# A graph network's norm between two attention layers: from its own step into the next projection

## The diff under test

The columns of wz2 are centred once, late in the first pass: their sums over the 256 rows come from a matmul with ones, and VectorE subtracts 1/256 of them. A product of the raw sum with centred columns equals the product of the centred sum with the raw columns. The transposes then take the raw X, wait for the sum alone, and the inverse deviation is the scale of the two copies out of the product. The moments are kept for all 25 blocks. One VectorE instruction makes all shifts, and ScalarE normalises the 25 blocks of X after the last copy, before its work in pass L2a.

```diff
+            def centre_columns(t):
+                if t in (413, 414):
+                    k = t - 413
+                    dve.wait_ge(columns_summed.sem, 1)
+                    vec.scalar_tensor_tensor(wz2[:, k, :], PS[6][:, 0:ZW], -1.0 / D, wz2[:, k, :], ALU.mult, ALU.add)\
+                        .then_inc(columns_centred.sem, 1)
...
                 else:
-                    writer = {"L1": "L0", "L2a": "L1"}[stage]
-                    dve.wait_ge(input_ready.sem, input_ready.at(writer, BLOCKS))
+                    ready = norms_of["gat"]
+                    dve.wait_ge(ready["summed"].sem, ready["summed"].at("gat", BLOCKS))
+                    dve.wait_ge(ready["rstd"].sem, ready["rstd"].at("gat", BLOCKS))
+                    vec.scalar_tensor_tensor(gat_variance[:], gat_moments[:, :, 0], -1.0, gat_rstd[:], ALU.mult, ALU.mult)\
+                        .then_inc(gat_shifted.sem, 1)
...
-            gat_edges("L1", [(0, gat_sum), (3, shift("gat")), (0, statistics("gat", x_block)),
-                             (1, free_variance("gat", input_ready, "L1")), (0, mean_variance("gat"))])
+            gat_edges("L1", [(0, gat_sum), (0, statistics("gat", x_block)), (0, mean_variance("gat")), (1, add_eps("gat"))])
...
+            def column_sums(t):
+                if t == 409:
+                    pe.wait_ge(tables_v.sem, 17)
+                    pe.wait_ge(weights_v.sem, 30)
+                    for k in range(KC):
+                        last = mm(PS[6][:, 0:ZW], ones[:], wz2[:, k, :], start=k == 0, stop=k == KC - 1)
+                    last.then_inc(columns_summed.sem, 1)
...
-            gat_edges("L1", [(0, turned_block("L1", X, input_ready)), (2, projection("L1", inT, in_copied, wz2, ZW))], 6)
+            pe.wait_ge(columns_centred.sem, KC)
+            gat_edges("L1", [(2, projection("L1", inT, in_copied, wz2, ZW)),
+                             (0, turned_block("L1", X, norms_of["gat"]["summed"]))], 3)
...
-                    sc.activation(at_block(by_head(tabD, h), b), bank[:, tabs + h:cols], ACT.Copy)
-                    sc.activation(at_block(Y, b)[:, 0:tabs + h], bank[:, 0:tabs + h], ACT.Copy).then_inc(projection_copied.sem, 1)
+                    gain = 1.0
+                    if layer == "L1":
+                        sig = norms_of["gat"]["rstd"]
+                        act.wait_ge(sig.sem, sig.at("gat", b + 1))
+                        gain = rstd_at("gat", b, v)
+                    sc.activation(at_block(by_head(tabD, h), b), bank[:, tabs + h:cols], ACT.Copy, scale=gain)
+                    sc.activation(at_block(Y, b)[:, 0:tabs + h], bank[:, 0:tabs + h], ACT.Copy, scale=gain)\
+                        .then_inc(projection_copied.sem, 1)
...
-            finish(slots(0, EARLY, [(0, applied("gat", input_ready)), (2, copied_input("L1", by(projected, "L1"))), (4, copy_out("L1", ZW, D))]))
-            finish(slots(EARLY, BLOCKS, [(0, applied("gat", input_ready)), (2, copied_input("L1", by(projected, "L1"))), (4, copy_out("L1", ZW, D))]))
+            outs = [(3, copy_out("L1", ZW, D)), (0, copied_input("L1", by(projected, "L1")))]
+            finish(slots(0, EARLY, outs))
+            finish(slots(EARLY, BLOCKS, outs))
+            act.wait_ge(gat_shifted.sem, 1)
+            for b in range(BLOCKS):
+                sc.activation(at_block(X, b), at_block(X, b), ACT.Identity, bias=variance_at("gat", b, 0),
+                              scale=rstd_at("gat", b, 0)).then_inc(kept.sem, 1)
             gat_edges("L2a")
```

More of the change, by code:

```diff
@@ L233, in build @@
         minus_half = sb("minus_half", [P, 1])
+        gat_moments = sb("gat_moments", [P, BLOCKS, 2])
+        gat_variance, gat_rstd = sb("gat_variance", [P, BLOCKS]), sb("gat_rstd", [P, BLOCKS])
         BLOCK_SHIFT = P.bit_length() - 1
@@ L332, in at_block, with moments_at, variance_at, rstd_at @@
             return buf[:, bass.ds(b, 1), :].rearrange("p o c -> p (o c)")
+        def moments_at(name, b, v):
+            return gat_moments[:, b, :] if name == "gat" else moments[:, NORM_PLACE[name] + v, :]
+        def variance_at(name, b, v):
+            i = b if name == "gat" else NORM_PLACE[name] + v
+            return (gat_variance if name == "gat" else variance)[:, i:i + 1]
+        def rstd_at(name, b, v):
+            i = b if name == "gat" else NORM_PLACE[name] + v
+            return (gat_rstd if name == "gat" else rstd)[:, i:i + 1]
         def by_head(table, heads):
@@ L423, in build @@
         loop_added = signal("loop_added", each_of(("L2a", "L2b"), BLOCKS))
-        input_ready = signal("input_ready", each_of(["L0", "L1"], BLOCKS))
+        input_ready = signal("input_ready", each_of(["L0"], BLOCKS))
         in_turned = signal("in_turned", each_of(TURNS, BLOCKS))
@@ L442, in build @@
                                   ("summed", "stats", "moments", "variance", "rstd")}
-                if name in ("gat", "self"):
+                if name == "self":
                     norms_of[name]["shift"] = signal(f"{name}_shift", {name: BLOCKS})
@@ L446, in build @@
                     norms_of[name]["centred"] = signal(f"{name}_centred", {name: BLOCKS})
-        kept = signal("kept", each_of(("L0", "L2b", "L3"), BLOCKS))
+        kept = signal("kept", each_of(("L0", "L1", "L2b", "L3"), BLOCKS))
+        gat_shifted = signal("gat_shifted", {"L2a": 1})
+        columns_summed = signal("columns_summed", {"L0": 1})
+        columns_centred = signal("columns_centred", {"L0": KC})
         TABLES = {"L0": 1, "L1": 1, "L2a": 1, "L2b": 1, "L3": 1}
@@ L519, in work @@
                 def work(b, v, r):
-                    i = NORM_PLACE[name] + v
                     pool.wait_ge(sig["variance"].sem, sig["variance"].at(name, b + 1))
-                    nc.gpsimd.tensor_tensor(rstd[:, i:i + 1], variance[:, i:i + 1], minus_half[:], ALU.pow)\
+                    nc.gpsimd.tensor_tensor(rstd_at(name, b, v), variance_at(name, b, v), minus_half[:], ALU.pow)\
                         .then_inc(sig["rstd"].sem, 1)
@@ L969, in sum_edges @@
                     group_breaks(t)
+                    centre_columns(t)
                     weight_tables(t)
@@ L1032, in gat_edges @@
                     dve.wait_ge(in_turned.sem, in_turned.at(before_it, BLOCKS))
-                else:
-                    writer = {"L1": "L0", "L2a": "L1"}[stage]
-                    dve.wait_ge(input_ready.sem, input_ready.at(writer, BLOCKS))
+                elif stage == "L1":
+                    dve.wait_ge(input_ready.sem, input_ready.at("L0", BLOCKS))
+                else:
+                    ready = norms_of["gat"]
[3 more added lines that the diff above has]
+                        .then_inc(gat_shifted.sem, 1)
                 vec.memset(ACC[:], 0.0).then_inc(sums_zeroed.sem, 1)
@@ L1302, in work @@
                 def work(b, v, r):
-                    i = NORM_PLACE[name] + v
                     dve.wait_ge(sig["stats"].sem, sig["stats"].at(name, b + 1))
                     dve.sem_inc(wait_carried.sem, 1)
-                    vec.bn_aggr(moments[:, i, :], stat[:, i, :]).then_inc(sig["moments"].sem, 1)
+                    vec.bn_aggr(moments_at(name, b, v), stat[:, NORM_PLACE[name] + v, :]).then_inc(sig["moments"].sem, 1)
                 return work
@@ L1312, in work @@
                 def work(b, v, r):
-                    i = NORM_PLACE[name] + v
                     dve.wait_ge(sig["moments"].sem, sig["moments"].at(name, b + 1))
-                    vec.tensor_scalar(variance[:, i:i + 1], moments[:, i, 1:2], EPS, None, ALU.add)\
+                    vec.tensor_scalar(variance_at(name, b, v), moments_at(name, b, v)[:, 1:2], EPS, None, ALU.add)\
                         .then_inc(sig["variance"].sem, 1)
@@ L1438, in self_sum @@
                 dve.wait_ge(branch_made.sem, branch_made.at("L2b", b + 1))
+                dve.wait_ge(kept.sem, kept.at("L1", b + 1))
                 vec.tensor_tensor(at_block(X, b), product_bank("L2b", b)[:, 0:D], at_block(X, b), ALU.add)\
@@ L1554, in sum_edges @@
                     group_breaks(k)
+                    column_sums(k)
             def gat_edges(stage, hops, behind=0):
@@ L1684, in work @@
                     if ready is not None:
-                        pe.wait_ge(ready.sem, ready.at("L2b" if layer == "Q" else layer, b + 1))
+                        pe.wait_ge(ready.sem, ready.at({"Q": "L2b", "L1": "gat"}.get(layer, layer), b + 1))
                     n = 1 if bank is not None else len(TURN_BANKS[layer])
```

## What the kernel has to compute

```python
def _layernorm(x, axis=-1, eps=1e-05):
    m = jnp.mean(x, axis=axis, keepdims=True)
    v = jnp.var(x, axis=axis, keepdims=True)
    return (x - m) / jnp.sqrt(v + eps)
...
x = _layernorm(x + _L1_gnn_ref(x, L1_gnn_W, L1_gnn_att, src, dst), axis=-1)
x = _layernorm(x + _L2_gnn_ref(x, edge_index, L2_gnn_W1, ...), axis=-1)
...
# the third layer (L2) begins with
h = (x @ W).reshape(num_nodes, H, C)
al_s = jnp.einsum('nhc,hc->nh', h, a_src)
al_d = jnp.einsum('nhc,hc->nh', h, a_dst)
```

## Where the time went without the edit

| what | value |
|---|---|
| median of 3 runs | 3743.68 us (3743.38 to 3746.13) |
| profiled execution, its time | 3751.99 us |
| profiled execution, its span | 3750.2 us |
| TensorE matmul busy | 2421.6 us (65%) |
| VectorE busy | 2018.7 us (54%) |
| GpSimd busy | 2225.6 us (59%) |
| ScalarE busy | 797.5 us (21%) |

### Its profile

How to read it: one execution, slowest core, us unless ns; L and a number is a source line. 1 busy time by engine, 2 the same in 40 slices (tenths; PEclk the granted TensorE clock), 3 DMA queues, 4 the chain that set the end, 5 groups by cost and what they waited for, 6 DMA issues and landing times.

```text
span 3750.2 us, 44316 instructions
## 1 busy us (share of the span) xinstructions
PE 2421.6 (65%) x9759; PEld 1656.7 (44%) x9759; DVE 2018.7 (54%) x7443; ACT 797.5 (21%) x2126; POOL 2225.6 (59%) x2434
## 2 busy tenths in 40 slices
PE   3564555936776774577677724444466688888887
PEld 1333333714444443344444514444453455555566
DVE  3554444626666674466666713333353366666677
ACT  1444445400000013000000300000002234443432
POOL 3666666466666646676666366666634366666535
PEclk8767666956666676566766755555555799999999
DMA  5665565145555543455555223333322255554411
GB/s 150 172 171 171 167 172 170 51 135 153 158 159 156 157 117 104 139 161 154 154 160 156 55 66 90 91 91 90 89 66 78 76 153 150 150 151 146 143 43 42
DMA packets 293515, 474.15 MB, mean 126 GB/s; under 512 B 63703, under 2 KB 166252, under 8 KB 293263
## 3 DMA queue, kind: packets, MB, share of 16 engines
q0 software_dynamic: 93184, 233.79, 23.9%
q1 hardware_dynamic: 200079, 237.52, 21.1%
HBM read 416.18 MB, written 54.91 MB: 126 GB/s over the span
## 4 chain that ended last, share of the span: by engine, by line
PE 45%; issue 21%; another core or an unknown queue 12%; DVE 11%; POOL 4%; ACT 2%; DMA 2%; DVEq 1%; SPq 0%; ACTq 0%; POOLq 0%
PE PS L1655 22%; PE PS L1578 5%; POOL work L617 4%; PE PS L1709 4%; PE PS L1551 4%; DVE ACC L1208 3%; PE PS L1730 2%; DVE work L1179 1%; PE PS L1692 1%; DMA work<-in_x,srcK 1%; PE PS L1635 1%; PE PS L1607 1%; PE PS L1764 1%; PE PS L1765 1%
## 5 line engine op out<-in xcount | busy, mean ns | idle before, releaser
L617 POOL DMA_INDIRECT work<-t_z,srcK x1248 | 1228.2, 984 | 635.4 <-issue 305.9
L1655 PE MATMUL PS<-work,M 128*128 128x260 f32 (+3 forms) x3328 | 1300.1, 511 | 469.2 <-issue 216.1
L1655 PEld LDWEIGHTS PS<-work,M 128*128 128x128 f32 x3328 | 750.6, 269 | 703.3 <-issue 494.6
L1208 DVE TENSOR_TENSOR ACC<-ACC,PS 128x260 f32 (+3 forms) x1614 | 589.3, 365 | 238.6 <-PE PS L1655 108.9
L617 POOL DMA_INDIRECT work<-t_x,srcK x416 | 395.7, 951 | 280.3 <-PE PS L1655 153.3
L617 POOL DMA_INDIRECT work<-in_x,srcK x416 | 397.3, 955 | 252.9 <-issue 116.0
L1551 PE MATMUL PS<-work,M 128*128 128x256 f32 x832 | 319.5, 525 | 269.0 <-issue 191.9
L1551 PEld LDWEIGHTS PS<-work,M 128*128 128x128 f32 x832 | 191.9, 256 | 390.8 <-issue 361.4
L1179 DVE TENSOR_TENSOR work<-work 128x256 f32<-128x256 f32 x800 | 328.2, 411 | 23.4 <-issue 19.9
L1841 ACT ACTIVATE work<-PS,group_begins 128x4 f32<-128x4 f32 (+1 forms) x100 | 26.2, 262 | 1446.7 <-remote 601.7
L1578 PE MATMUL PS<-Y,w 128*128 x832 | 284.4, 428 | 58.1 <-issue 37.4
(11 more groups left out here) (240 smaller groups left out, 2816.6 us busy)
## 6 DMA issues: line engine op xcount, KB each, us to landing
M<-t_hot SPq DMA_DIRECT2D x416, 256.0 KB
work<-t_dhot SPq DMA_DIRECT2D x416, 128.0 KB
t_hot<-M SPq DMA_DIRECT2D x104, 256.0 KB
work<-t_z,srcK POOLq DMA_INDIRECT x1248
t_dhot<-work SPq DMA_DIRECT2D x104, 128.0 KB
work<-in_x,srcK POOLq DMA_INDIRECT x416
work<-t_edge SPq DMA_DIRECT2D x104, 64.0 KB
work<-t_x,srcK POOLq DMA_INDIRECT x416
```

The lines of the kernel that those rows point to most:

```text
L617: pool.indirect_dma_start(out=slots[:, j, 0:width], out_offset=None, in_=table[:, :], in_offset=bass.IndirectOffsetOnAxis(ap=srcK[:, k:k + ...
L1208: ins = vec.tensor_tensor(sums, sums, PS[k % SUMS[stage]][:, 0:cols], ALU.add)
L1655: mm(PS[k % n][:, 0:cols], M[:, k % (4 * G), :], slots_of[:, k % RING[stage], 0:cols], start=True, stop=True)\
```

## On the chip

The kernel needs nearly the same time, 0.19% less.

The changed kernel took 3736.89 us (median of 20 runs) where the kernel before took 3744.6 us beside it (20 runs). The ratio is 0.9981, with a 95% interval of 0.9973 to 0.9989. Against 3744.6 us that is 7.1 us less, between 4.1 and 10.1. The predicted 3738 us is 1.1 us above the measured median.

A forecast was written before the change was run, and what follows sets the result against it. It took the chain of the last 15 blocks between the first attention pass and the second's gathers as the bound; -5.8 us there plus 0.3 us for centring gave -5.5 us, so 3738 us, range 3731.5 to 3742.5.

The forecast's parts named there:

- The sum: Whole kernel: 5.8 us less from the late blocks plus 0.3 us for centring makes -5.5 us.
- in the early ten blocks little changes: Ten early blocks of the first attention pass: VectorE and the sum steps set the pace, so little changes.
- VectorE's pitch stays at about 1.2 us: Last 15 blocks: the removed per-block shift sat in gaps, so VectorE keeps about 1.2 us a block and TensorE follows.
- the last table copy ends 5.8 us earlier, counted from the late sums on: Late blocks, before the second pass's gathers: last table copy ends at about 1449.3 in place of 1455.10, 5.8 us earlier.
- The tail behind the last sum: After the last late sum: transposes 0.4, copy 0.38, two projections of 1.06, scaled copies and hand-overs 0.8 us.
- a slow projection: Late blocks before the change: TensorE's first projection takes 1.76 us where later ones take 1.06.
- The way to the other side: Late blocks: TensorE stays slow, 15 blocks at about 2.2 us, some 9 us late, 3753 us; chance of slower 0.07.
- the normalisations cost nothing: ScalarE before the second pass's first rows land: 25 normalisations in one run, 15 us, fit and cost nothing.
- centring costs 0.3 us: Late in the first pass: two column matmuls and two VectorE updates add 0.3 us in all.

## Looking back

### Why the prediction was right in sum and where its steps missed

**What made the kernel faster.** TensorE no longer waits for a block's statistics, its power and its normalising before it transposes. With only the wait for the inverse deviation put back into the changed kernel, the stretch from step 400 of the first attention pass to the first gather of the next one grew from 51.43 to 56.39 us (58.35 us in the kernel before), and the ratio to the kernel before went from 0.9981 to 1.0003 (0.9991 to 1.0016). So 4.96 of the 6.92 us won there belong to the wait. The other 1.96 us are what remains when that wait is back: ScalarE's normalising off the path, the shift gone, the addition of epsilon in another place, TensorE's earlier place; they were not taken apart. One piece has a number of its own: with epsilon alone put back into its old place the stretch was 52.64 us, 1.21 us more.

**The sum.** The forecast was 5.5 us less; the traces show 6.92 us in the stretch, the timed runs 7.1 us (4.1 to 10.1). The direction, the mechanism and the range held. That the sum came so near is in part luck: the ten early blocks, worked on between the last steps of the pass, brought 3.54 us that were not forecast, and the 15 late ones, behind the pass, 2.2 us less than forecast.

**Step "in the early ten blocks little changes": wrong, and the largest miss.** The forecast had VectorE and the sum steps set the pace there. From step 400 to step 415 the kernel took 22.22 us in place of 25.76, 3.54 us less. Before, TensorE's first projection came at 1412.57 us, and the first two stood in front of the sum steps at a lower clock (1.76 and 1.41 us in the chain of waits, the later ones 0.89); from 1412.11 us on the chain ran over TensorE without a gap, to right ahead of the add of step 415. Now the first projection comes at 1404.18 us, and the clock is at 1.00 from 1406 us on, while VectorE still has sums to make. Three runs show what it takes. With TensorE's early blocks six steps behind VectorE's in place of three, this stretch was 24.11 us. With the lag of three in the kernel before, without the fold, it was 52.55 us, since each sum step then waited for the normalising of a block. The lag of three is worth something only because the fold took that wait away. With the addition of epsilon back in its old place it was 23.88 us: VectorE's sums into X then start beside GpSimd's scaling and take up to 0.84 us, as in the kernel before, in place of 0.42.

**Step "VectorE's pitch stays at about 1.2 us": wrong.** The pitch is the time from one late block's sum to the next. It rose to 1.45 us, and the run of the 15 late sums from 17.95 to 20.44 us. The forecast looked at what was removed (the shift) and not at what changed its place: epsilon is now added behind the aggregation, so GpSimd's power starts in the same moment as VectorE's next sum and takes 0.84 us in place of 0.55. With that one instruction put back the pitch was 1.21 us. The same move had a good side that the forecast did not see either, in the early blocks (above); in all it won 1.21 us.

**Step "the last table copy ends 5.8 us earlier, counted from the late sums on": right mechanism, size off.** The late blocks brought 3.59 us (27.43 to 23.84 us from the first late sum to the last copy's end). In the forecast's terms the run of the sums is the one mis-sized: it was taken as unchanged and grew by 2.49 us. The tail behind the last sum, forecast at 3.7 us, took 3.40 us. But the sums were not the only limit: after an idle gap of 3.05 us TensorE's first three projections took 1.76, 1.76 and 1.46 us, the later ones 0.89 to 1.11. With the pitch alone restored the stretch from the first late sum to the first gather was 0.45 us shorter, with the clock alone kept up by six idle matmuls in the gap 0.18 us, with both together 2.67 us. With both, the last copy ended 21.49 us behind the first late sum, 5.94 us less than before: about the 5.8 us of the forecast. These are single traces of each kernel. Whoever finds one of two such limits and mends it sees nearly nothing.

**A reading to put right.** The forecast set a slow projection at 1.76 us beside later ones at 1.06. The first number is from the chain of waits, the second from the timeline, where records of one engine overlap. In the chain alone they are 1.76 and 0.89 us, in the timeline alone 1.96 and 1.06.

**The way to the other side, TensorE at half its clock through all late blocks: did not come.** The granted clock was 0.60 on average in the first 8.54 us of the late blocks and 1.00 again from 1432.60 us on.

**Step "the normalisations cost nothing": right.** All 25 ended at 1461.9 us, after 12.4 us in place of the 15 forecast, and 10.8 us ahead of the rows that the next work waited for (1472.74 us).

**Step "centring costs 0.3 us": about right up to the end of the first pass, open behind it.** The two column updates stand in the chain at the end of the first pass with 0.37 us each. From the add of step 400 of that pass to the first work behind it, it was 10.42 us (660.07 to 670.49) in place of 9.96 us (659.45 to 669.41), 0.46 us more; all six traces with centred columns have 10.42 or 10.43 us there, both without have 9.95 or 9.96. Behind that, to the first gather of the next pass, it was 87.81 us in place of 85.15, with TensorE's clock granted at 0.58 from 670 to 676 us where it was 1.00. In the kernel before with the lag of three, which runs the same code up to there, the clock was 0.72 and this part took 86.90 us; so the clock differs there between executions too, and whether centring has a share in it is not shown. The start of step 400 of the next pass (1399.81 against 1399.87 us) shows nothing of either: in the other traces that mark lies between 1396.01 and 1402.35 us.

### What to carry to other kernels

A norm in front of a projection can be folded into it (centred columns once, the inverse deviation at the eviction), and then the matmul engine waits for the sum only; look for what this lets start earlier, here the lag of three steps for the early blocks, which cost 26.8 us without the fold and won 1.33 us with it. When an instruction leaves an engine's queue, list also the ones that change places, and check which instruction of another engine will now start beside them. Where a loop ends later than its slowest engine explains, look for a second limit of about the same length, and test the two mendings together.

### What the runs showed of the hardware

- GpSimd's power of 128x1 took 0.55 us when it started 0.11 us ahead of VectorE's sum of two on-chip tiles (128x256), and mostly 0.84 us when the two started in the same moment; it set the loop's pitch. The Trainium skill, "SBUF — State Buffer", section "Who interferes with whom", says that a VectorE instruction with two SBUF inputs contends with a GpSimd instruction that reads SBUF. The trace agrees where the two start together: 0.84 against 0.55 us. In two turns of the changed kernel (1432.78 and 1442.77 us) the power kept its 0.55 us, and the sum took 0.46 us in place of 0.39. In the early blocks of the kernel before, and of the changed one with epsilon in its old place, the sum was the one that grew, beside GpSimd's scaling: to 0.84 us when it started 0.06 us behind it, where it is 0.42 in the changed kernel.
- An idle gap of 3.05 us on TensorE was followed by projections at half the clock (0.60 granted on average over 8.54 us); six matmuls of 2.75 us in all, which nobody reads, put into the gap kept it at 1.00.
- ScalarE's copy of 128x260 with a scale for each partition took 0.48 us where the plain copy took 0.38; the one of 128x4 took 0.26 in place of 0.17.
- The same stretch repeats to a hundredth of a microsecond in different executions (22.22 us from step 400 to step 415 in two kernels, 23.88 us in two others), while the gather passes behind it scatter over 13.7 us. A change of a few microseconds is read from its stretch, not from the span.
